# Moving GpSimd's adds behind the last gates, a power operation for the last deviation, and a shorter gate chain

## The diff under test

On GpSimd a new function makes batch 7's reciprocal deviation by one power operation and one Newton step, in place of three Newton steps on VectorE; it stands ahead of batch 6's remaining adds. Of these, the adds from chunk 7 on wait for a new semaphore that VectorE raises once batch 7's gates are written. VectorE drains batch 6's chunks 8, 9 and 10 ahead of the norm instead of 11, 12 and 13 behind it, and ScalarE the others; TensorE issues one chunk instead of two between the transposes of the norm and the router's products. The gate chain loses three operations, in the loop too, and what remains is reordered: the `eps` row is written last.

```diff
--- before.py
+++ after.py
@@ -62,7 +62,9 @@
     HEAD_N = sum(HEAD.values())
 
 
-    DRAIN_VEC = (11, 12, 13)
+    DRAIN_VEC = (8, 9, 10)
+    BEFORE_H2 = 13
+    ADDS_AHEAD = 7
     VEC_PAIRS = (0, 1, 2, CHUNKS // 2 - 1)
     LAST_HEAD = {13: 1, 14: 2, 15: 2}
     DRAIN = [(B - 2, q) for q in range(sum(LAST_HEAD.values()), CHUNKS)] + [(B - 1, q) for q in range(CHUNKS)]
@@ -161,6 +163,7 @@
         top8 = sb("top8", [P, NT, 8])
         rest = sb("rest", [P, NT, E + 2])
         gsel = sb("gsel", [P, NT, E])
+        minus_half = sb("minus_half", [P, 1, NT])
 
         h2_of = [sb("h2_last", [D, T]), sb("h2", [D, T])]
         h2_parts_of = [sb("h2_parts_last", [D, 2, T], F16), sb("h2_parts", [D, 2, T], F16)]
@@ -202,7 +205,7 @@
         fin_chain = sem("fin_chain")
         den_chain = sem("den_chain")
         nwt_chain = sem("nwt_chain")
-        nwt2_chain = sem("nwt2_chain")
+        pow_chain = sem("pow_chain")
         seeded = sem("seeded")
         rstd_done = sem("rstd_done")
         seeded2 = sem("seeded2")
@@ -259,6 +262,7 @@
         pool_fin = sem("pool_fin")
         drain_vec = sem("drain_vec")
         drain_act = sem("drain_act")
+        last_gates = sem("last_gates")
         last_pair = sem("last_pair")
         last_y = sem("last_y")
         last_chain = sem("last_chain")
@@ -626,9 +630,26 @@
             base(0)
             schedule(pool, body)
 
+            def last_deviation():
+
+                pow_c = Chain(pow_chain)
+                pow_c.start(pool, 0)
+                pow_c.link(pool.memset(minus_half[:, :, :], -0.5))
+                pool.wait_ge(seeded2, B)
+                y, u = nr[:, 2, SECOND, :], nr[:, 3, SECOND, :]
+                pow_c.link(pool.tensor_tensor(y, nr[:, 0, SECOND, :], minus_half[:, :, :], ALU.pow))
+                pow_c.link(pool.tensor_tensor(u, y, y, ALU.mult))
+                pow_c.link(pool.tensor_tensor(u, u, nr[:, 1, SECOND, :], ALU.mult), alone=True)
+                pow_c.link(pool.tensor_scalar(u, u, 1.5, None, ALU.add))
+                pool.tensor_tensor(y, y, u, ALU.mult).then_inc(rstd_done, 1)
+
+            last_deviation()
+
             n = B - 2
             for q in range(DRAIN[0][1], CHUNKS):
                 i, cc = divmod(q, CPT)
+                if q == ADDS_AHEAD:
+                    pool.wait_ge(last_gates, 1)
                 if cc:
                     wait_drained(pool, n, q)
                     if (n, i * CPT) in DRAIN:
@@ -786,15 +807,15 @@
             act.wait_ge(y_done, B - 2)
             mine = [c for c in DRAIN if not drain_on_vec(*c)]
             for n, q in mine:
-                if n == B - 2 and q < DRAIN_VEC[0]:
+                if n == B - 2 and q <= BEFORE_H2:
                     drain_chunk(n, q)
             h2_out(B - 1)
             for n, q in mine:
-                if n == B - 2 and q > DRAIN_VEC[0]:
+                if n == B - 2 and q > BEFORE_H2:
                     if q == CHUNKS - 1:
                         router_exp(B - 1)
                     drain_chunk(n, q)
-            wait_drained(act, B - 1, 0)
+            act.wait_ge(last_gates, 1)
             for n, q in mine:
                 if n == B - 1:
                     drain_chunk(n, q)
@@ -942,13 +963,12 @@
                 gate_c.link(dve.tensor_tensor(gsel[:, :, :], prb[:, :, 0:E], rest[:, :, 0:E], ALU.subtract))
                 gate_c.link(dve.tensor_reduce(chosen, gsel[:, :, :], AX_X, ALU.add))
                 gate_c.link(dve.scalar_tensor_tensor(den, total, FFN_EPS, chosen, ALU.mult, ALU.add))
-                gate_c.link(dve.reciprocal(inv, den))
-                gate_c.link(dve.tensor_tensor(share, chosen, inv, ALU.mult))
-                dve.tensor_scalar(eps_of[other(n)][:, :], share, FFN_EPS, None, ALU.mult)
-                gate_c.link(dve.tensor_scalar(limited, share, FFN_EPS, None, ALU.max))
-                gate_c.link(dve.reciprocal(total, limited))
-                gate_c.link(dve.scalar_tensor_tensor(den, inv, scal[:, 3:4], total, ALU.mult, ALU.mult))
-                gate_c.link(dve.tensor_tensor(gate_of[other(n)][:, :, :], gsel[:, :, :], wide(den), ALU.mult))
+                dve.reciprocal(inv, den)
+                gate_c.link(dve.scalar_tensor_tensor(limited, den, FFN_EPS, chosen, ALU.mult, ALU.max))
+                gate_c.link(dve.reciprocal(share, limited))
+                gate_c.link(dve.scalar_tensor_tensor(gate_of[other(n)][:, :, :], gsel[:, :, :], scal[:, 3:4],
+                                                     wide(share), ALU.mult, ALU.mult))
+                gate_c.link(dve.scalar_tensor_tensor(eps_of[other(n)][:, :], chosen, FFN_EPS, inv, ALU.mult, ALU.mult))
                 gate_c.end()
 
             def experts(n, q):
@@ -1162,17 +1182,16 @@
 
             finish_group(B - 1, NG - 1)
             second_moments(B - 1)
-            dve.wait_ge(seeded2, B)
-            newton(dve, Chain(nwt2_chain), 0, SECOND, rstd_done)
+            for q in DRAIN_VEC:
+                drain_chunk(B - 2, q)
             dve.wait_ge(rstd_done, B + 2)
             normalise(xs2, xt[:, B - 1], 1, xs2_done)
-            for q in DRAIN_VEC:
-                drain_chunk(B - 2, q)
             dve.wait_ge(h2_done, B)
             dve.tensor_copy(h2_parts_of[0][:, 0, :], h2_of[0][:, :]).then_inc(h2_hi_done, 1)
             split_h2(B - 1)
             router(B - 1)
             router_gates(B - 1)
+            dve.engine_nop().then_inc(last_gates, 1)
 
             n_last = [0]
 
@@ -1436,10 +1455,10 @@
                 drain_chunk(B - 2, q)
             pe.wait_ge(att_done, last + 1)
             h2_turn(B - 1)
-            for q in rest_q[9:11]:
+            for q in rest_q[9:10]:
                 drain_chunk(B - 2, q)
             route(B - 1)
-            for q in rest_q[11:]:
+            for q in rest_q[10:]:
                 drain_chunk(B - 2, q)
             pe.wait_ge(h2_split, B)
             for q in range(CHUNKS):
```

## What the kernel has to compute

```python
h = _layernorm(x) * (1 + ca) + sa
x = x + ga * attention(h)                  # 16 heads of 8 features
h = _layernorm(x) * (1 + cb) + sb          # (x - m) / sqrt(v + 1e-5)
logits = h @ router_w.T + router_b
probs = softmax(logits)
top_p, top_i = top_k(probs, 6)
top_p = top_p / (sum(top_p) + EPS)         # EPS = 1e-10
gate = scatter(top_p at top_i)             # T x 16
acc = maximum(sum(gate), EPS)
out = sum over e of (h @ expert_w[e]) * gate[:, e]
out = out / acc + EPS * sum(top_p)
x = x + gb * out
```

## Where the time went without the edit

| | us |
|---|---|
| three runs: lowest, median, highest | 454.75, 456.47, 457.14 |
| the profiled execution's own time | 455.03 |
| its span | 453.3 |
| busy in the span: TensorE, ScalarE, VectorE, GpSimd | 380.1, 325.7, 290.2, 238.7 |
| 417 to 432 us (15.00 us): TensorE, ScalarE, VectorE, GpSimd busy | 9.89, 3.21, 12.67, 12.09 |
| 432 to 453.3 us (21.30 us): the same | 9.56, 10.56, 17.29, 6.08 |

### One profiled run, no edit

How to read it: one execution, slowest core, us unless ns; L and a number is a source line. 1 busy time by engine, 2 the same in 40 slices (tenths; PEclk the granted TensorE clock), 3 DMA queues, 4 the chain that set the end, 5 groups by cost and what they waited for, 6 DMA issues and landing times.

```text
span 453.3 us, 12994 instructions
## 1 busy us (share of the span) xinstructions
PE 380.1 (84%) x4321; PEld 139.4 (31%) x4321; DVE 290.2 (64%) x832; ACT 325.7 (72%) x434; POOL 238.7 (53%) x306
## 2 busy tenths in 40 slices
PE   2349886979999799979999899979997999994680
PEld 2213331333333233333333233423333333432330
DVE  8701481546656875587648873786658654689897
ACT  1328996898779687887779677948787778854180
POOL 4645241350578246953597358715793457146751
PEclk9979997999999899999999999969999999997766
DMA  1559562264226332462326232623255232000010
GB/s 59 209 130 228 159 219 73 56 208 115 57 56 209 116 81 54 113 202 59 79 55 224 65 84 58 230 59 77 54 159 158 68 71 56 1 13 12 1 29 17
DMA packets 40431, 45.00 MB, mean 99 GB/s; under 512 B 6200, under 2 KB 27472, under 8 KB 40400
## 3 DMA queue, kind: packets, MB, share of 16 engines
q1 hardware_dynamic: 40384, 44.60, 34.8%
q10 hardware_dynamic: 16, 0.00, 0.0%
HBM read 23.22 MB, written 21.36 MB: 98 GB/s over the span
## 4 chain that ended last, share of the span: by engine, by line
PE 51%; DVE 22%; ACT 11%; issue 7%; POOL 3%; SPq 2%; DMA 2%; DVEq 1%; ACTq 0%; POOLq 0%
PE ps L1287 18%; PE ps L1310 15%; PE ps L1272 10%; ACT probs L731 7%; PE ps L1217 5%; DVE parts L855 3%; PE ps L1276 2%; DVE gated L964 2%; POOL g_parts L524 1%; POOL acc L545 1%; DMA qry<-guard_scr 1%; DVE h_parts L1092 1%; DVE g_parts L892 1%; ACT parts L687 1%; DVE ffn_row L972 1%
## 5 line engine op out<-in xcount | busy, mean ns | idle before, releaser
L731 ACT ACTIVATE probs<-ps 128x1024 f32<-128x1024 f32 x256 | 255.0, 1031 | 65.9 <-PE ps L1276 60.7
L545 POOL TENSOR_TENSOR acc<-acc,gated 128x512 f32<-128x512 f32 x75 | 99.6, 1329 | 111.7 <-DVE gated L964 110.6
L1287 PE MATMUL ps<-probs,vals 128*32 128x512 f32 x1024 | 141.2, 624 | 0.0
L1272 PE MATMUL ps<-qry,keys 64*64 64x256 bf16 (+2 forms) x1536 | 91.5, 290 | 18.9 <-DMA qry<-guard_scr 9.4
L1310 PE MATMUL ps<-we_parts,h_parts 128*128 128x512 f16 x336 | 93.8, 393 | 15.8 <-DVE h_parts L1092 15.1
L1272 PEld LDWEIGHTS ps<-qry,keys 64*64 64x64 bf16 x1536 | 34.1, 106 | 130.7 <-issue 96.8
L964 DVE TENSOR_TENSOR gated<-ps,gate_n 128x512 f32<-128x512 f32 x75 | 51.4, 688 | 31.6 <-PE ps L1310 30.0
L1276 PE MATMUL ps<-qry,keys 64*64 64x128 bf16 x1024 | 59.3, 220 | 0.0
L1310 PEld LDWEIGHTS ps<-we_parts,h_parts 128*128 128x128 f16 x336 | 25.0, 99 | 58.6 <-issue 26.2
L1276 PEld LDWEIGHTS ps<-qry,keys 64*64 64x64 bf16 x1024 | 30.9, 109 | 0.0
L900 DVE RECIPROCAL rden<-ps 128x16 f32<-128x16 f32 x32 | 8.0, 251 | 34.0 <-PE ps L1217 33.9
(11 more groups left out here) (171 smaller groups left out, 431.9 us busy)
## 6 DMA issues: line engine op xcount, KB each, us to landing
qry<-qry_scr SPq DMA_DIRECT2D x64, 192.0 KB
qry_scr<-parts SPq DMA_DIRECT2D x8, 768.0 KB, 3.8
keys<-keys_scr SPq DMA_DIRECT2D x64, 96.0 KB
qry_scr<-parts SPq DMA_DIRECT2D x8, 512.0 KB, 2.9
keys_scr<-parts SPq DMA_DIRECT2D x8, 384.0 KB, 2.5
xt<-in_L_attn_x_dram SPq DMA_DIRECT2D x16, 128.0 KB, 3.8
keys_scr<-parts SPq DMA_DIRECT2D x8, 256.0 KB, 2.4
qry_scr<-parts SPq DMA_DIRECT2D x8, 256.0 KB, 2.6
```

The lines of the kernel that those rows point to most:

```text
L545: pool.tensor_tensor(acc[:, i], acc[:, i], gated[:, (i * (CPT - 1) + cc - 1) % 2], ALU.add).then_inc(added, 1)
L731: act.activation(probs[:, t % 2, 2 * j:2 * j + 2, i, :], ps[:, 2 * j:2 * j + 2, :], ACT.Exp, scale=SCALE).then_inc(expd, 1)
L1272: mm(ps[r * RB:(r + 1) * RB, 2 * j + half, cols], keys[rows_, sl, j, at:at + RB], qry[rows_, sl, j, WEIGHED, cols], start=True, stop=True, ...
L1287: ins = mm(ps[VW * hh:VW * hh + VW, SUM_BANKS[t % 2], :], vals[:, i, HG * t + hh, :], probs[:, t % 2, hh, i, :], start=(i == 0), stop=(i = ...
```

## On the chip

Change in run time: +0.62%.

The changed kernel takes 459.43 us, the median of nine runs (456.9 to 460.22); the kernel before took 456.3 us beside it (nine runs, 453.04 to 457.48). The ratio is 1.0062, with an interval from 1.0037 to 1.0087: slower by 2.8 us (0.0062 x 456.3), with 1.7 to 4.0 us inside the interval.

What follows compares the result with a forecast made beforehand. The last gates bound the end before; after, GpSimd does: gates 9.7 us earlier, then 19.2 us of work, tile 1's pair 1.9 us later less some 0.4, so +1.5 us, 458.0 us, range 455.2 to 460.6.

Steps and rivals of the forecast that it cites:

- the gates bound the tail: End of the program: VectorE's chain reaches the last gates at 431.4 us before; the change makes them ready near 421.7 us.
- The 4-element operation: VectorE's L944 in the last gate chain: 2.08 us while GpSimd adds, 0.17 us a batch earlier.
- The forecast's own terms: Ahead of the gates: norm after power chain near 411 instead of 415.04, 1.3 us back, products 1 us, gate chain about 5.5.
- the two adds ahead take something back: Norm of the last batch: two GpSimd adds still run beside it, which takes 1.3 us back from the gain.
- the gain upstream is given back on GpSimd: After the last gates: GpSimd's moved work sets the end; tile 1's pair 1.9 us later, less some 0.4 us, sum +1.5 us.
- the size of the work behind the gates: GpSimd after the gates: seven adds 10.1 us, finish of batch 6 7.6, pair for tile 1 1.5; 19.2 us together.
- the likeliest case: Whole kernel: time within 0.5% of the kernel before, chance 0.54, against 0.10 faster and 0.36 slower.
- The way to a clear slowdown: Norm: first power operation over a microsecond and two adds hold it up; gates near 423.5, time 460.2 us.

## Looking back

### Why the prediction was right in its mechanism and short in its size

All times on the tail are counted from the last attention sum's addition to `xt`, at 406.16 us in the profile before and 408.90 us after; the old scale is that of the profile before. The pause is GpSimd's new wait for the last gates, the finish of batch 6 the five operations that add its gated sum to `xt`, a drain the multiplication of a chunk by its gates, and a pair the sum of two drained chunks of batch 7.

**The main cause.** The pause makes GpSimd late, and its first pair of batch 7, which VectorE needs for tile 1, sets the end. Before, GpSimd finished batch 6 at 432.52 us (26.36 us into the tail) and then idled 5.09 us until ScalarE had drained the pair's chunks. After, it idles 8.51 us until the gates are written, finishes batch 6 at 443.20 us (34.30 us into the tail), 7.94 us later, and starts its pair without a wait. So 7.94 us of delay less 5.09 us of slack leaves 2.85 us, and the pair ended 2.93 us later in the tail (35.65 us into it instead of 32.72). Before, the pair had lain ready for 0.58 us when VectorE took it up, after only 0.09, which gives 0.49 us back; from there to the end VectorE took 10.92 us against 10.90, and the tail is 2.46 us longer. VectorE's own work ahead of that, stretched by GpSimd's adds, does not set the end: VectorE was through with it at 439.63 us and waited 5.02 us for the pair. The pause alone, put into the kernel before, gave the whole slowdown: 459.8 us against 456.65 us, a ratio of 1.0062 (0.0018 to 0.0107 above one). The changed kernel with only the pause taken out ran in 453.78 us, a ratio of 0.9948 to the kernel before. The shorter gate chain alone was level (0.9984, interval 0.9954 to 1.0013).

**That the gates bound the tail.** The first step of the prediction holds for the kernel before: behind its gates VectorE waited for other engines only 0.33 us up to the end, and with the pause taken out of the changed kernel the first drain behind the gates came 2.69 us earlier in the tail than before and the tail was 2.25 us shorter. The gates were forecast near 421.7 us on the old scale; the first drain behind them starts 15.73 us into the tail, which is 421.89 us. The 4-element operation that the forecast took as the sign of a stretched chain, 2.08 us there, took 0.16 us in the median over the eight batches. The parts: the norm started 4.2 us earlier (4.0 forecast); the gate chain from logits to the written gate took 4.15 us instead of 9.91 (5.8 us saved, about 5.5 forecast); the stretch from the transposes to the router's last product 2.82 instead of 4.10 us (1.3 saved, 1 forecast); the power chain 2.35 us from the seed to its result (2 forecast). The forecast's own terms, with the 1.3 us that it took back for the norm, add up to 9.2 us and not to the 9.7 that it went on with; 9.5 was measured, so that the gates came within 0.2 us of the forecast is in part luck. The pause by itself reaches nearly all of the 9.5 us: put alone into the kernel before, it brought the first drain 8.87 us earlier (16.40 us into the tail instead of 25.27), and its gate chain, not shortened at all, took 4.8 us. The chain itself loses two operations and not three; three fewer stand ahead of the written gates, as the `eps` row moved behind them.

**That the two adds ahead take something back.** They did: the norm's four operations took 2.98 us beside them, against 1.11 us undisturbed before. The forecast took 1.3 us back for this, and it was 1.9.

**That the gain upstream is given back on GpSimd.** This was the deciding step and it held: the gates came 9.5 us earlier, and the end of the tail 2.46 us later.

**The step that failed: the size of the work behind the gates.** The forecast put 19.2 us between the gates and the end of the pair for tile 1, had that pair 1.9 us later than before, and came to +1.5 us. The work measured 19.83 us (424.72 to 444.55). The seven adds took 10.60 us instead of 10.1: three of them ran 1.50 or 1.51 us beside VectorE's own sums of tile 0, and the gaps were 0.17 us, not 0.13. The finish took 7.80 us (7.6 forecast), the pair 1.27 (1.5 forecast). With the gates 0.2 us later than forecast, that pair ended 35.65 us into the tail, which is 441.81 us on the old scale against a forecast of 441.0. Its end before was taken as 439.1 us, by halving a profile row that holds two pairs; the first pair alone took 1.27 us and ended at 438.88. So the pair came 2.93 us later and not 1.9: 0.6 us from the work, 0.2 from the gates and 0.2 from the misread end. From there on VectorE saved 0.47 us (11.01 us to the end instead of 11.48) where 0.4 was forecast. So the likeliest case, within half a per cent, was missed by the measured ratio of 1.0062, though its interval begins at 1.0037; 459.43 us lies in the range but 1.4 us above the forecast of 458.0.

**The way to a clear slowdown that the forecast named.** It was a first power operation of over a microsecond and two adds that hold up the whole norm, with the gates near 423.5 us and a time of 460.2 us. The power operation did take 1.05 us, the norm was held up for 1.9 us, and 459.43 us is nearer to that time than to the forecast. But the gates came at 421.9 us: the slowdown arose in the work behind them.

**What was not in the forecast: the power operation is no faster than the Newton steps it replaces.** With the pause alone, VectorE ran its three steps of four operations undisturbed between 411.93 and 414.28 us, 2.35 us. The power chain on GpSimd takes the same 2.35 us, of which the power operation is 1.05. Before, the three steps took 5.43 us (409.58 to 415.01), because GpSimd was adding beside them. So the power chain, with the drains ahead of the norm, paid where GpSimd was not paused: with the pause taken out of the changed kernel the norm ended 7.67 us into the tail, against 9.99 before. Together with the pause it did not pay there: the norm ended 7.66 us into the tail, against 6.93 with the pause alone, where GpSimd's two adds were done before the norm. No run had the power operation by itself.

### What to carry to other kernels

Before an engine is paused for another's sake, look at the first thing that anyone waits for behind its paused work, and read the idle time just ahead of it: that is the slack, and what the pause delays beyond it can come out at the end (here 7.94 us against 5.09, and a tail 2.46 us longer). Ask too where the displaced work goes: here it went into the stretch in which both engines sum batch 7, and the quiet that it left for the gates was not a gain at the end. The rest of the change kept its gain: without the pause the kernel was 2.4 us faster than before.

### What the runs showed of the hardware

In the rows below, an operation of VectorE that reads two tensors in SBUF ends only after the operation that GpSimd had running beside it. The timeline of the kernel after, three operations of VectorE and two of GpSimd:

```profile
435.40 2.34 POOL L671 TENSOR_TENSOR acc<-acc 128x1024 f32<-128x1024 f32 x1
435.50 2.38 DVE L1218 TENSOR_TENSOR xt<-xt,probs 128x128 f32<-128x128 f32 x1
437.81 0.68 DVE L1181 TENSOR_TENSOR probs<-ps,gate_last 128x512 f32<-128x512 f32 x1
437.81 1.27 POOL L673 TENSOR_TENSOR ffn_row<-acc 128x512 f32<-128x512 f32 x1
438.41 1.22 DVE L1209 TENSOR_TENSOR probs<-probs 128x512 f32<-128x512 f32 x1
```

L1218, 0.29 us when GpSimd is quiet, lasts 2.38 us and ends at 437.88, right behind GpSimd's operation, which ended at 437.74. L1209, 0.68 us when GpSimd is quiet, lasts 1.22 us and ends at 439.63, 0.55 us behind GpSimd's, which ended at 439.08. The drain L1181, whose large input comes from PSUM, takes its usual 0.68 us beside GpSimd. GpSimd pays too: 1.50 us instead of 1.26 for an add beside VectorE's sums.

The Trainium skill describes this on the page "SBUF — State Buffer", section "Who interferes with whom": a VectorE instruction with two inputs in SBUF contends with a GpSimd instruction that reads SBUF, and one with at most one such input, outside the two-port modes, does not. The trace agrees, with 2.38 us against 0.29 and 0.68 us unchanged. The same section counts `tensor_scalar` among the operations that can take the shared ports; the norm's four, 2.98 us beside two adds and 1.11 us without, agree with it.

That an operation of 4 elements a partition can be the dearest of its chain was new to me: the power operation took 1.05 us on GpSimd where a multiplication of the same shape took 0.20. Whether that is its price each time or that of its first use was not tried, since it runs once. A hint at the first use, and no more: GpSimd's first `tensor_scalar` in the kernel before, on 16 elements a partition, took 1.16 us, and a later one of that shape, with another function, 0.25.
